# Links between the two attentions reordered, guards issued by ScalarE, and cross attention's values and inverses moved inside SBUF

## The edit

The order of the links between self attention and the pipeline changes on SP, DVE and POOL: the cross output weights are loaded early, the first guards are loaded before most other transfers, the third normalisation input is multiplied earlier, and the feed-forward weights are loaded, measured, scaled and rounded in later steps. The guards of the pipeline's steps are issued by ACT in place of SP. The unnormalised output goes from `u_sb`, now three buffers deep, straight into `un_g` in SBUF, in four transfers per step, where it went through DRAM. The sums lie on 32 partitions with 256 elements each, where it was 128 with 64, and their inverses are spread from SBUF, in four transfers per half.

```diff
+    NU_SB = 3
+    SUM_ROWS = 2
-        u_sb = m_.sb("u_sb", [P, 2, TH])
+        u_sb = m_.sb("u_sb", [P, NU_SB, TH])
-        sums = m_.sb("sums", [P, 2, TH // 8])
-        recip = m_.sb("recip", [P, 2, TH // 8])
+        sums = m_.sb("sums", [NH * SUM_ROWS, 2, TH // SUM_ROWS])
+        recip = m_.sb("recip", [NH * SUM_ROWS, 2, TH // SUM_ROWS])
...
         def _(sp):
-            def store_u(m):
+            def move_u(m):
                 n, g = divmod(m, NG)
                 sp.wait_ge(s["u_taken"], m + 1)
                 need(sp, s["recip_done"], n - 1)
-                sp.dma_start(sums[32 * g:32 * g + 32, n % 2, :], u_sb[HD:P:VW, m % 2, :].rearrange(
-                    "h (j t) -> h j t", j=8)).then_inc(sums_in[m % 2], 16)
-                sp.dma_start(u_cross[n, g], u_sb[:, m % 2, :]).then_inc(u_stored[m % 2], 16)
+                rows = NG * SUM_ROWS
+                sp.dma_start(sums[rows * g:rows * g + rows, n % 2, :], u_sb[HD:P:VW, m % NU_SB, :].rearrange(
+                    "h (j t) -> h j t", j=SUM_ROWS)).then_inc(sums_in[m % NU_SB], 16)
+                need(sp, s["o_g"], 2 * n - 2)
+                for h in range(HG):
+                    at = (g % 2 * HG + h) * HD
+                    sp.dma_start(un_g[at:at + HD, n % 2, g // 2, :], u_sb[h * VW:h * VW + HD, m % NU_SB, :]
+                                 ).then_inc(u_moved[m % NU_SB], 16)
-            def store_inv(n):
+            def spread_inv(n):
                 sp.wait_ge(s["recip_done"], n + 1)
-                sp.dma_start(inv_cross[n].rearrange("x (j t) -> (x j) t", j=8), recip[:, n % 2, :]
-                             ).then_inc(s["inv_stored"], 16)
-            def load_g_u(n):
-                ...
-            def load_g_inv(n):
-                sp.wait_ge(s["inv_stored"], 16 * n + 16)
                 need(sp, s["attn_g"], n)
                 for c in range(KC):
-                    sp.dma_start(inv_g[:, c, :], heads(inv_cross, n, c)).then_inc(g_in[n % 2], 16)
+                    for j in range(SUM_ROWS):
+                        inv = recip[NH // KC * SUM_ROWS * c + j:NH // KC * SUM_ROWS * (c + 1) + j - 1, n % 2, :]
+                        row = inv.ap[0][0]
+                        cols = slice(j * TH // SUM_ROWS, (j + 1) * TH // SUM_ROWS)
+                        sp.dma_start(inv_g[:, c, cols], bass.AP(
+                            inv.tensor, inv.offset, [[SUM_ROWS * row, NH // KC], [0, HD], [1, TH // SUM_ROWS]])
+                            ).then_inc(inv_in, 16)
...
             sp.dma_start(wo_f[:, :, :], ...)
+            sp.dma_start(wo_g[:, :, :], io["xwo"].rearrange("(c p) n -> p c n", p=P)).then_inc(s["wo_g_in"], 16)
...
                 if after == 0:
+                    load_f_u(3)
                     store_parts(0)
+                    load_f_inv(3)
                     for a in range(2):
                         load_q(0, a)
-                    load_f_u(3)
-                    load_f_inv(3)
-                    store_parts(1)
-                    load_q(1, 0)
                 store_self(b, g, 1)
             run_groups(sp, group)
+            store_parts(1)
+            load_guard(0)
+            load_q(1, 0)
+            load_guard(1)
             load_q(1, 1)
-            (waits for self_stored, load_f_sums(6, 7), load_guard(0), load_guard(1), the load of wo_g,
-             the loads of the feed-forward weights, store_f_inv(6, 7))
             for i in range(N + 3):
                 for g in range(NG):
                     m = i * NG + g
                     if step(m - 1):
-                        store_u(m - 1)
-                    if step(m + 2):
-                        load_guard(m + 2)
+                        move_u(m - 1)
+                    (i == 0, g == 0: waits for self_stored, load_f_sums(6, 7); i == 0, g == 1: the loads of the
+                     feed-forward weights; i == 1, g == 0: store_f_inv(6, 7))
...
-                    if g == 1 and half(i - 1):
-                        store_inv(i - 1)
-                        load_g_u(i - 1)
                     if g == 2:
                         if half(i - 1):
-                            load_g_inv(i - 1)
+                            spread_inv(i - 1)
...
         def _(act):
+            def load_guard(m):
+                act.wait_ge(s["guard_done"], m + 1)
+                for k in range(2):
+                    nc.scalar.dma_start(q_aug[ROWS + k:ROWS + k + 1, m // NG % 2, m % NG].rearrange(
+                        "s h (c t) -> s (h c) t", t=P), guard[:, m % 2, k, :]).then_inc(guard_in[m % 2], 16)
             (after all else of a step:)
+                    if step(m + 2):
+                        load_guard(m + 2)
-                    if i == 0 and g == 3:
+                    if i == 2 and g == 0:
                         (rounding of the feed-forward weights)
...
         def _(pool):
+                if k == 22:
+                    normalise_f(3)
...
-            normalise_f(3)
...
         def _(dve):
-            for n in range(2):
-                rest(n)
-                third_part(n)
+            rest(0)
+            third_part(0)
+            rest(1)
             for a in range(2):
                 add_residual("f", 2, a)
             statistics("f", 2)
             for m in range(3):
                 for c in range(CH):
                     maxima(m, c)
+                if m == 0:
+                    third_part(1)
                 if m >= 1:
                     split(m - 1)
-            invert_self_sums(6, N)
-            for k in range(2):
-                dve.wait_ge(s[f"w_in{k}"], 16)
-                nc.vector.tensor_reduce(w_largest[:, k:k + 1], w[k], AX_X, ALU.max,
-                                        apply_absolute_value=True).then_inc(s["w_max"], 1)
             for a in range(2):
                 add_residual("f", 3, a)
             (in the pipeline: invert_self_sums(6, N) at i == 0, g == 1; w_largest at i == 1, g < 2;
              the scales at i == 1, g == 3; the last rounding step at i == 2, g == 1 and 3)
```

More of the change, by code:

```diff
@@ L68, in program @@
         u_self=dram("u_self", [B, 2, NG, P, TH], F32),
-        u_cross=dram("u_cross", [B, 2, NG, P, TH], F32),
         inv_self=dram("inv_self", [B, 2, NH, TH], F32),
-        inv_cross=dram("inv_cross", [B, 2, NH, TH], F32),
         xq_bias=dram("xq_bias", [P, KC], F32),
@@ L780, in attend @@
             "max_mm", "max_taken", "turned", "guard_high", "guard_done", "scores_done", "exp_done", "pv_done",
-            "u_taken", "recip_done", "inv_stored",
+            "u_taken", "recip_done",
             "attn_g", "o_g", "y_g", "stats_g", "seen_g", "mv_g", "var_g", "mean_g", "rstd_g", "shift_g", "xn_g",
@@ L785, in attend @@
         f_in = [m_.sem(f"f_in{j}") for j in range(2)]
-        g_in = [m_.sem(f"g_in{j}") for j in range(2)]
+        inv_in = m_.sem("inv_in")
         q_in = [[m_.sem(f"q_in{j}{a}") for a in range(2)] for j in range(2)]
         guard_in = [m_.sem(f"guard_in{j}") for j in range(2)]
-        u_stored = [m_.sem(f"u_stored{j}") for j in range(2)]
-        sums_in = [m_.sem(f"sums_in{j}") for j in range(2)]
+        u_moved = [m_.sem(f"u_moved{j}") for j in range(NU_SB)]
+        sums_in = [m_.sem(f"sums_in{j}") for j in range(NU_SB)]
         x2T_stored = [m_.sem(f"x2T_stored{j}") for j in range(2)]
@@ L805, in attend @@
         u_self = scratch["u_self"].rearrange("b f g p t -> (b f) g p t")
-        u_cross = scratch["u_cross"].rearrange("b f g p t -> (b f) g p t")
         inv_self = scratch["inv_self"].rearrange("b f x t -> (b f) x t")
-        inv_cross = scratch["inv_cross"].rearrange("b f x t -> (b f) x t")
         x2T_dram = scratch["x2T"].rearrange("b f p c t -> (b f) p c t")
@@ L893, in store_u @@
                 need(sp, s["recip_done"], n - 1)
-                sp.dma_start(sums[32 * g:32 * g + 32, n % 2, :], u_sb[HD:P:VW, m % 2, :].rearrange(
-                    "h (j t) -> h j t", j=8)).then_inc(sums_in[m % 2], 16)
-                sp.dma_start(u_cross[n, g], u_sb[:, m % 2, :]).then_inc(u_stored[m % 2], 16)
-            def store_inv(n):
-                sp.wait_ge(s["recip_done"], n + 1)
-                sp.dma_start(inv_cross[n].rearrange("x (j t) -> (x j) t", j=8), recip[:, n % 2, :]
-                             ).then_inc(s["inv_stored"], 16)
-            def load_g_u(n):
-                for k in range(2):
[L905 to L908, removed]
-            def load_g_inv(n):
-                sp.wait_ge(s["inv_stored"], 16 * n + 16)
+                rows = NG * SUM_ROWS
[7 more added lines that the diff above has]
+            def spread_inv(n):
+                sp.wait_ge(s["recip_done"], n + 1)
                 need(sp, s["attn_g"], n)
                 for c in range(KC):
-                    sp.dma_start(inv_g[:, c, :], heads(inv_cross, n, c)).then_inc(g_in[n % 2], 16)
+                    for j in range(SUM_ROWS):
[5 more added lines that the diff above has]
+                            ).then_inc(inv_in, 16)
             def store_x2(n):
```

(47 more changed lines are left out.)

## The computation

```python
x = layernorm(x + self_attention(x))            # causal, rotary, 16 heads of 16, 4 key heads
x = layernorm(x + cross_attention(x, ctx))      # 16 heads, 77 context tokens
x = layernorm(x + ffn(x))                       # 256 -> 1024 -> 256, per-tensor int8 rounding, GELU
# cross attention:
scores = einsum('bhnd,bhmd->bhnm', q, k) * scale
attn = softmax(scores)
o = einsum('bhnm,bhmd->bhnd', attn, v)          # then o @ Wo.T + bo
```

## Baseline

| | before |
|---|---|
| median of 3 runs | 994.51 us (991.8 to 995.18) |
| profiled execution | 994.8 us, span 993.1 us |
| mean granted PE clock | 0.895 of full speed |
| busy: PE, DVE, ACT, POOL | 835.4, 714.8, 598.6, 249.3 us |
| 600 to 620 us: PE, DVE, ACT busy; clock | 13.58, 10.38, 5.25 us; 0.66 |
| 620 to 640 us: the same | 3.60, 7.04, 1.02 us; 0.59 |
| 640 to 660 us: the same | 18.17, 11.16, 13.94 us; 0.73 |
| 740 to 760 us: the same | 18.15, 14.17, 15.03 us; 1.00 |
| 800 to 820 us: the same | 16.00, 8.42, 7.61 us; 0.57 |
| start of the feed-forward | 883 us |

### Its profile

How to read it: one execution, slowest core, us unless ns; L and a number is a source line. 1 busy time by engine, 2 the same in 40 slices (tenths; PEclk the granted TensorE clock), 3 DMA queues, 4 the chain that set the end, 5 groups by cost and what they waited for, 6 DMA issues and landing times. The chain is left out here.

```text
span 993.1 us, 17879 instructions
## 1 busy us (share of the span) xinstructions
PE 835.4 (84%) x5356; PEld 362.3 (36%) x5356; DVE 714.8 (72%) x2004; ACT 598.6 (60%) x844; POOL 249.3 (25%) x285
## 2 busy tenths in 40 slices
PE   7878579999899989999999897397899878469585
PEld 4534123333333333333333435144455434232253
DVE  3879949888688978888889414454767456259797
ACT  2623246676577656666766683185676647249885
POOL 2000021222122221122211453031332211218076
PEclk9968569999899999999999997587999869679799
DMA  7664343212222111222213227546767774312022
GB/s 234 191 194 146 117 124 99 80 52 68 75 83 84 50 51 65 89 68 68 67 44 102 60 89 163 160 130 186 194 194 199 195 194 146 127 43 85 1 75 96
DMA packets 84040, 111.45 MB, mean 112 GB/s; under 512 B 26981, under 2 KB 57962, under 8 KB 80874
## 3 DMA queue, kind: packets, MB, share of 16 engines
q1 hardware_dynamic: 83946, 110.27, 37.2%
HBM read 66.51 MB, written 42.94 MB: 110 GB/s over the span
## 5 line engine op out<-in xcount | busy, mean ns | idle before, releaser
L1234 ACT ACTIVATE tl_probs<-tl_scores_ps 128x1024 f32<-128x1024 f32 (+3 forms) x384 | 294.3, 813 | 161.3 <-PE tl_scores_ps L1055 160.5
L669 DVE CUSTOM_DVE_ANT_0 sa_unused<-sa_mx_ps,sa_mask 128x512 bf16<-128x512 f32 (+3 forms) x512 | 222.1, 486 | 36.9 <-PE sa_mx_ps L652 32.2
L652 PE MATMUL sa_mx_ps<-sa_k_aug,sa_q_aug 96*128 96x512 bf16 (+3 forms) x768 | 218.3, 346 | 21.2 <-DVE sa_part_max L669 11.7
L1055 PE MATMUL tl_scores_ps<-sa_q_aug,sa_k_aug 98*128 98x512 bf16 (+3 forms) x768 | 185.9, 333 | 22.8 <-DVE sa_guard L693 6.6
L673 DVE TENSOR_REDUCE sa_part_max<-sa_mx_ps 128x1 f32<-128x512 f32 x256 | 165.0, 683 | 28.0 <-PE sa_mx_ps L652 25.9
L1070 PE MATMUL tl_u_ps<-tl_probs,sa_v_aug 128*32 128x512 f32 (+3 forms) x1536 | 166.5, 506 | 1.6 <-POOL tl_probs L1429 1.5
L1429 POOL TENSOR_SCALAR_AFFINE_SELECT tl_probs<-tl_probs 128x512 f32<-128x512 f32 x128 | 81.4, 637 | 341.3 <-ACT tl_probs L1234 341.0
L652 PEld LDWEIGHTS sa_mx_ps<-sa_k_aug,sa_q_aug 96*128 96x128 bf16 x768 | 70.7, 99 | 176.3 <-DVE sa_part_max L669 104.9
L1287 ACT ACTIVATE tl_probs<-tl_scores_ps 77x1024 f32<-77x1024 f32 x64 | 65.0, 1015 | 68.2 <-PE tl_scores_ps L1133 68.0
L1055 PEld LDWEIGHTS tl_scores_ps<-sa_q_aug,sa_k_aug 98*128 98x128 bf16 x768 | 64.5, 99 | 97.9 <-ACT tl_probs L1234 37.6
L1133 PE MATMUL tl_scores_ps<-sa_q_aug,tl_k_aug 98*77 98x512 bf16 x128 | 44.3, 431 | 24.6 <-ACT tl_probs L1287 9.0
(11 more groups left out here) (153 smaller groups left out, 1054.4 us busy)
## 6 DMA issues: line engine op xcount, KB each, us to landing
u_self<-tl_u_sb SPq DMA_DIRECT2D x32, 256.0 KB, 2.5
u_cross<-tl_u_sb SPq DMA_DIRECT2D x32, 256.0 KB, 5.1
q_parts<-pj_parts SPq DMA_DIRECT2D x8, 768.0 KB, 3.8
sa_q_aug<-q_parts SPq DMA_DIRECT2D x16, 384.0 KB
xq_parts<-tl_parts SPq DMA_DIRECT2D x8, 768.0 KB, 6.6
sa_q_aug<-xq_parts SPq DMA_DIRECT2D x16, 384.0 KB, 5.2
pj_xT<-in_xT SPq DMA_DIRECT2D x8, 512.0 KB, 5.3
sa_q_aug<-q_parts SPq DMA_DIRECT2D x16, 256.0 KB
```

Source lines behind the costliest of these rows:

```text
L652: mm = pe.matmul(self.mx_ps[:, f % NMAX, at:at + w], self.q_aug[0:ROWS, g, h, c * P:(c + 1) * P], self.k_aug[0:ROWS, g, k0:k0 + w], start= ...
L669: last = nc.vector.tensor_tensor_reduce(self.unused[:, f % self.NMAX, at:at + w], scores_in, self.mask[:, TH - w:TH], 1.0, -3.0e38, ALU.ad ...
L1055: mm = pe.matmul(scores_ps[:, x, y, 0:w], k_self[0:ROWS + 2, g, kb * P:(kb + 1) * P], q_self[0:ROWS + 2, g, 2 * x + y, half * TH + q0:half ...
L1234: nc.scalar.activation(probs[:, u % NBUF, 2 * x:2 * x + 2, 0:w], scores_ps[:, x, :, 0:w], ACT.Exp, scale=QK_SCALE).then_inc(self_exp, 1)
```

## On the chip

Slower: a run takes 0.61% more time than it did.

The changed kernel took 998.15 us (median of 11 runs, 995.7 to 1005.21); the kernel before, run beside it, 993.5 us (median of 11, 991.8 to 999.37). The ratio is 1.0061, with a 95% interval of 1.0038 to 1.0083: the change made the kernel slower by 0.6%, where it was forecast to make it 2.3% faster.

What follows compares the result with a forecast made beforehand. PE was taken to bound the pipeline, and waits the link. Credits of 15 + 4 + 5 less 4 gave 20 us, plus 2 for PE's clock: 994.5 - 22 = 972.5 us; predicted 972, 960 to 984 in 8 cases of 10.

Steps and rivals of the forecast that it cites:

- The link: From self attention to the cross attention pipeline: nothing bounds but waits; removing two PE waits credited with 15 of 16.4 us.
- The 2 us credited to PE's clock: PE's clock, down to 0.59 in the link, should recover earlier, for a gain of 2 us.
- ACT's issue of the guards: In the pipeline: 1.20 us per step, 38 us over 32 steps, charged 4 us because ACT idles about a quarter.
- worst case, 38 us: ACT's issues stand between scores and exponentials in every step: 38 us paid against 24 gained, 1008 us; slower had chance 0.09.
- The credit of 5 us for guards: In the pipeline: guards no longer queue behind SP's other transfers, which takes 6.7 us of PE's waiting; 5 us credited.
- The step that failed: Pipeline's last halves: PE waits 12.1 us for normalised values; avoiding DRAM, less a longer reciprocal, credited with 4 us.
- the reciprocal at 2.2 us: In the pipeline: a reciprocal four times as long per partition, about 2.2 us for 0.54.
- full clock and idle quarter: In the pipeline: PE busy about 18 of 20 us at full clock, ACT idle for about a quarter.

Runs made afterwards that it cites:

- the fast kernel: Reordered links and guards issued by ACT, values and inverses through DRAM as before, against the kernel before: 978.12 us, ratio 0.9804.

## Afterwards

### Why the prediction was wrong

The main cause of the outcome: the change consists of a gain of 2.0% and a loss of 2.6%, and the prediction priced the second as a gain of 4 us. With the reordered links alone, the kernel took 973.57 us (ratio 0.9795 to the kernel before). With ACT's guards as well it took 978.12 us (0.9804). With the moves inside SBUF added to that, which is the changed kernel, 998.15 us (1.0061): the moves cost some 25 us.

- The link was right. The prediction credited 15 us for two waits of PE between the two attentions, 8.91 and 7.49 us. Both went away, the second step behind them started 19.0 us earlier, and by itself the link is worth about 20 us. The 2 us credited to PE's clock are inside that and were not separated: from 620 to 640 us the granted clock was 0.59 before, 0.74 in the kernel after, and 1.00 with the links alone.
- ACT's issue of the guards was priced at 4 us, and its worst case, 38 us, was named as the strongest way to a slower end. Moving the guards to ACT made no difference that could be told without the moves (0.9804 against 0.9795). It saved 1.8% with them: with the moves and the guards both on SP the kernel took 1021.12 us. The credit of 5 us for guards that no longer queue behind SP's other transfers did not come: without the moves, PE's wait for guards from 660 to 880 us was 5.6 us with SP issuing them and 11.7 us with ACT, while its wait for queries fell from 8.9 to 1.8 us, and the times could not be told apart. The 2.5 us in the kernel after stand beside 15.8 us of waiting for queries.
- The step that failed: "Without the trip through DRAM, one store of inverses with its landing and the reload fall away ... I credit 4 us." It priced the new route by what falls away and by the reciprocal, and gave the transfers that come in no term at all. Per half SP now issues 16 moves and 4 spreading transfers for 9 issues that fall away; four moves take 2.4 to 4.2 us, and four spreading transfers 3.6 us. Nor did the way get shorter: the transfer that left DRAM out stood in SP's list where the reload had stood, and from the reciprocal to the multiplication it took 15.6 us in place of 13.5 (means of the second to the sixth half); only in the last half, with SP's list all but empty, it took 7.8 us for 9.8. PE's wait for the normalised values, which was to shrink by 4 us, was 12.1 us before and 17.6 us after, and as long, 17.8 us, in the kernel with links and ACT's guards but without the moves: they brought nothing there.
- How the moves cost it: SP's list runs in order, and the queries of a coming half pass through it twice, as a store and as a load. In the kernel after, the load came 12.8 us after the queries were ready on DVE, in the kernel without the moves 7.8 us, and the pace, the time that one half takes in the pipeline, was 30.8 us for 26.1. PE's wait for queries from 660 to 880 us was 15.8 us with the moves and 1.8 us without. Over the kernels tried, a longer delay mostly went with a slower pace, 15.6 us with 34.3 us at the slow end, but not always: the kernel before had 11.0 us and a pace of 27.1. With the same transfers in another order, queries ahead of moves, the wait was 6.9 us and the kernel took 991.93 us (0.9979), 8 us less than after. That part is shown as the list's order.
- What it was not: the wait of SP for the output projection, at the head of the list, since with a third buffer that took it away the kernel took 998.86 us (1.0033); nor mainly the longer reciprocal, since with it cut from 1.73 to 0.53 us the kernel took 995.45 us (1.0012), some 5 us less, at the edge of the noise. The prediction had put the reciprocal at 2.2 us.
- What stays open: with the inverses through DRAM and only the values moved in SBUF the kernel took 989.85 us (0.9915), and with half of the moves from the third half on 986.86 us (0.9892), so both parts cost, some 11 us for the values and 15 us for the inverses. Leaving out half of the values' moves saved 1.7%, no less than the 1.1% of all of them by that count, so the two costs may not simply add; the intervals are too wide to tell. Three spare transfers per step in the fast kernel, with nothing waiting for them, cost about 8 us (981.37 us, 0.9882), so SP's issue time is not the whole price. The rest may lie in what stands behind what in the list (with queries first, the sums came late in their place and DVE waited 2.21 us for them), and how it divides was not settled. Placing the spreading earlier in SP's list was not tried.

That the range missed follows from the same step: the range was built around the gain of the link, and had no case in which SP's list itself sets the pace. SP's issues had no price in the sum. Yet in the trace before, its issues add up to 85.1 us of the 120 us from 700 to 820 us, so that it was already the busiest list but for PE's, 103.6 us. In the same stretch PE's mean granted clock was 0.87 and ACT was idle for 45 us, over a third: the prediction's full clock and idle quarter hold for stretches such as 740 to 760 us.

### What to carry to other kernels

Before moving data by more and smaller transfers, add up the issuing queue's own time per period of the pipeline, as one does for an engine, and look at what stands behind the new issues in its list: a queue that issues in order delays every later link, and the link that suffers need not have anything to do with the data that was moved. A way with fewer stations is not a shorter one while its transfer stands at the same place of a busy list, and it is worth nothing if that data was not what the others waited for. When a change has several parts, price each on its own, and give every transfer that comes in a term.

### What the runs showed of the hardware

- One transfer of 32 KB from 16 partitions to 16 partitions took SP 0.61 us to issue (2.44 us for four), more than one of 256 KB over 128 partitions did before (0.45 us in most steps): four small ones cost five times the issue time of the one that they replaced. The Trainium skill, "DMA: Bandwidth & Descriptors", section "Issuing engines are not separate DMA queues", says that starting transfers on several engines saves only the issuing time, "which is usually small relative to the DMA itself". Here it was not small: a move landed after a median of 2.3 us, the issue of one took 0.61 us and that of the four of a step 2.4 to 4.2 us, and taking eight guard issues per half from SP to ACT saved 1.8% in the kernel with the moves.
- The issue of the same four moves took 2.44 us in quiet steps and 4.23 us right behind the spreading of the inverses and the store of the queries. The spreading transfers, which read one partition's row for sixteen, took about 0.9 us each. The traces don't show what the longer issues waited for.
- The moves inside SBUF took traffic away (DMA share 0.57 from 700 to 820 us for 0.70 in the kernel with links and ACT's guards, 137 GB/s for 191) and the kernel still became slower: more traffic was not what slowed it.
